# A three-layer field-interaction tower: five passes of layer 0 ahead, three between layer 1's, and an earlier order of weight pieces

### What does this kernel compute?

```
e = stack([tbl_f[ids[:, f]] for f in range(39)], axis=1)      # (512, 39, 32), f32
hidden = e
for i in range(3):
    z = einsum('bmd,bnd->bmnd', e, hidden).reshape(B, -1, 32)   # products of fields and hidden rows
    cur = relu(einsum('bcd,co->bod', z, W[i]) + b[i])           # 200 outputs
    hidden, direct = (cur[:, :100], cur[:, 100:]) if i != 2 else (cur, cur)
    finals.append(direct)
h = concat([sum(concat(finals, axis=1), axis=-1), dense_ctx], axis=1)
h = relu(h @ W_top1 + b_top1); h = relu(h @ W_top2 + b_top2); y = h @ W_top3
```

### What was edited?

Layer 0 leads by five passes, and its last three stand between the first passes of layer 1. The second pass is no longer cut in two. Two pieces of layer 1's weights are loaded by ScalarE ahead of the pairs of chunk 0 and split before the first products; the third is loaded by SyncE behind the pairs of chunk 1 and split behind the second pass. ScalarE issues the store of chunk 2's rows, behind its second conversion. The stores of chunks 6 and 7 come behind the first loads of layer 1.

```diff
-LEAD = CHUNKS
+LEAD = 5
 PASSES = [(0, c) for c in range(LEAD)]
 for chunk in range(CHUNKS):
     PASSES.append((1, chunk))
     if chunk + LEAD < CHUNKS:
         PASSES.append((0, chunk + LEAD))
...
-HALVED = (0, 1, LAST)
+HALVED = (0, LAST)
...
-LO_FIRST = (END_UNIT[0] - 1,)
-SPLIT_BEHIND = {FIRST_UNIT[PASS_OF[1, 0]] - 1 + n: FIRST_PIECE[1] + n for n in range(EARLY_PIECES, LAYER_PIECES)}
-SPLIT_BEHIND |= {1 + n: FIRST_PIECE[1] + n for n in range(EARLY_PIECES)}
+LO_FIRST = (END_UNIT[0] - 1, END_UNIT[1] - 1)
+SPLIT_BEHIND = {FIRST_UNIT[PASS_OF[1, 0]] - 1 + n: FIRST_PIECE[1] + n for n in range(EARLY_PIECES + 1, LAYER_PIECES)}
+SPLIT_BEHIND |= {END_UNIT[1] - 1: FIRST_PIECE[1] + EARLY_PIECES}
...
         # SyncE (store_x now takes the engine that issues it)
-            store_x(0)
-            store_x(1)
+            store_x(sp, 0)
+            store_x(sp, 1)
             load_pairs(sp, 1)
-            store_x(2)
-            for c in range(2, CHUNKS):
-                if c + 1 < CHUNKS:
-                    store_x(c + 1)
+            load_raw(sp, FIRST_PIECE[1] + EARLY_PIECES)
+            for c in range(2, LEAD):
+                store_x(sp, c + 1)
                 load_pairs(sp, c)
+            sp.wait_ge(x_stored[0], 16 * GATHERS)
             load_fields(0, 0, 0, UNIT, 0)
             wait_stored(0)
             load_hidden(0, 0, 0)
             load_fields(0, 0, UNIT, FIELD_TILES[0] - UNIT, 1)
-            load_raw(sp, FIRST_PIECE[1] + 2)
             load_raw(sp, FIRST_PIECE[1] + 3)
             load_hidden(0, 1, 2)
             load_fields(0, 1, 0, FIELD_TILES[1], 2)
             load_raw(sp, FIRST_PIECE[1] + 4)
+            for c in range(LEAD + 1, CHUNKS):
+                store_x(sp, c)
...
         # ScalarE
-            load_raw(act, FIRST_PIECE[1])
+            for n in range(EARLY_PIECES):
+                load_raw(act, FIRST_PIECE[1] + n)
             for n in range(W0_PIECES):
                 split_hi(n)
+            split_hi(FIRST_PIECE[1])
             load_pairs(act, 0)
-            for n in range(1, EARLY_PIECES):
-                load_raw(act, FIRST_PIECE[1] + n)
+            split_hi(FIRST_PIECE[1] + 1)
             for k in range(len(UNITS)):
                 make_hi(k)
+                if k == END_UNIT[0] - 1:
+                    store_x(act, 2)
                 if k in SPLIT_BEHIND:
                     split_hi(SPLIT_BEHIND[k])
...
         # VectorE
             for n in range(W0_PIECES):
                 fold(n)
                 split_lo(n)
+            for n in range(EARLY_PIECES):
+                split_lo(FIRST_PIECE[1] + n)
             make_products(0)
             for k in range(len(UNITS)):
                 if k in LO_FIRST:
                     make_lo(k)
-                    split_lo(SPLIT_BEHIND[k])
+                    if k in SPLIT_BEHIND:
+                        split_lo(SPLIT_BEHIND[k])
```

More of the change, by code:

```diff
@@ L279, in load_mirror, with store_x, store @@
                              ).then_inc(mirror_loaded[n], 16)
+        def store_x(engine, c):
+            def store(first, count, row):
+                rows = x_rows[c, row:row + count * GATHER_FIELDS, :].rearrange("f (b d) -> (f b) d", d=DIM)
+                engine.dma_start(rows.rearrange("(q r) d -> r q d", r=GATHER),
+                             gathered[0:GATHER, c, first:first + count]).then_inc(x_stored[c], 16)
+            if c > 0:
+                engine.wait_ge(gathered_chunk[c], 16 * GATHERS)
+                store(0, GATHERS, 0)
+                store(0, REPEATED_GATHERS, FIELDS)
+                return
+            for q in range(GATHERS):
+                engine.wait_ge(gathered_first[q], 16)
+                if q < REPEATED_GATHERS:
+                    first = x_rows[c, q * GATHER_FIELDS, :]
+                    rows = bass.AP(tensor=first.tensor, offset=first.offset,
+                                   ap=[[DIM, GATHER], [FIELDS * CHUNK, 2], [1, DIM]])
+                    engine.dma_start(rows, gathered[0:GATHER, c, q:q + 1].to_broadcast([GATHER, 2, DIM])
+                                 ).then_inc(x_stored[c], 16)
+                else:
+                    store(q, 1, q * GATHER_FIELDS)
         def load_pairs(engine, c):
@@ L310, in _ @@
         def _(sp):
[L311 to L334, removed]
             def load_hidden(g, grid, part):
```

### What did one profiled run look like?

One profiled execution on the slowest core, in us unless ns is written; L12 is line 12 of the kernel. 1 busy time (PEld: TensorE's weight loads), 2 busy tenths in 40 slices (PEclk: granted clock), 3 DMA queues, 4 the chain that ended last, 5 costly groups with the idle time before them and its releaser, 6 DMA issues.

```text
span 395.4 us, 5901 instructions; the slowest of 8 cores (393.3 to 395.4 us)
## 1 busy us (share of the span) xinstructions
PE 350.5 (89%) x2363; PEld 346.2 (88%) x2363; DVE 342.6 (87%) x234; ACT 217.8 (55%) x510; POOL 29.8 (8%) x29
## 2 busy tenths in 40 slices
PE   0046599988999999999999999999999999999992
PEld 0045599987999999999999999999999999999992
DVE  1255699999999999999999999999999999999820
ACT  1133456573647474748374656576576767475720
POOL 4778000000000000000000000000000000000000
PEclk9999599999999999999999999999999999999996
DMA  6394879997749775776758283998566463720000
GB/s 188 68 247 114 234 235 257 283 262 181 183 117 215 199 181 168 194 191 159 194 145 225 64 234 97 233 213 202 142 137 183 96 190 87 225 53 0 2 0 0
DMA packets 24099, 63.20 MB, mean 160 GB/s; under 512 B 7415, under 2 KB 12955, under 8 KB 23969
## 3 DMA queue, kind: packets, MB, share of 16 engines
q1 hardware_dynamic: 20079, 57.49, 56.3%
q10 hardware_dynamic: 3226, 5.03, 4.2%
q0 software_dynamic: 768, 0.32, 0.9%
HBM read 60.66 MB, written 2.17 MB: 159 GB/s over the span
## 4 chain that ended last, share of the span: by engine, by line
PE 73%; DMA 11%; DVE 6%; SPq 3%; POOL 2%; issue 2%; ACT 0%; ACTq 0%
PE mix L677 70%; DMA x_rows<-gathered 6%; DMA hidden<-hidden_rows 3%; DVE z_lo L607 3%; POOL gathered L428 2%; DVE z L593 2%; PE mix L692 2%; DMA gathered<-table,table_rows 1%; SPq L287 1%; DVE w_split L560 1%; SPq L295 1%; DMA all_ids<-ids 1%; SPq L316 1%; PE mix L699 0%; DVE mixed L601 0%
## 5 line engine op out<-in xcount | busy, mean ns | idle before, releaser
L677 PE MATMUL mix<-w_split,z_hi 126*128 126x400 f32 (+2 forms) x1104 | 223.4, 352 | 26.7 <-ACT z_hi L450 26.5
L677 PEld LDWEIGHTS mix<-w_split,z_hi 126*128 126x128 f32 (+2 forms) x1104 | 198.8, 191 | 27.2 <-issue 25.6
L450 ACT ACTIVATE z_hi<-z 126x1792 fp32r<-126x1792 f32 (+5 forms) x91 | 136.8, 1503 | 114.0 <-DVE z L593 114.0
L607 DVE TENSOR_TENSOR z_lo<-z,z_hi 126x1792 fp32r<-126x1792 f32 (+5 forms) x91 | 160.7, 1767 | 0.3 <-ACT z_hi L450 0.3
L593 DVE TENSOR_TENSOR z<-fields,hidden 126x1792 f32<-126x1792 f32 (+3 forms) x81 | 144.5, 1783 | 6.5 <-PE mix L677 5.3
L677 PEld LDWEIGHTS mix<-w_split,z_lo 126*128 126x128 f32 (+2 forms) x1104 | 137.5, 193 | 13.9 <-DVE z_lo L607 13.8
L677 PE MATMUL mix<-w_split,z_lo 126*128 126x200 f32 (+2 forms) x1104 | 139.2, 276 | 10.4 <-DVE z_lo L607 10.4
L495 ACT ACTIVATE mix<-mix,bias 100x32 f32<-100x32 f32 x176 | 45.1, 258 | 0.0
L495 ACT ACTIVATION_READ_ACCUMULATOR mix<-mix,bias 100x1 f32 x176 | 36.3, 206 | 0.0
L457 ACT ACTIVATE copied<-mix 128x400 f32<-128x400 f32 x24 | 12.1, 505 | 40.7 <-PE mix L677 28.6
L593 DVE TENSOR_TENSOR z<-pairs,x_own 117x1792 f32<-117x1792 f32 (+2 forms) x10 | 16.4, 1647 | 18.7 <-DMA pairs<-x_rows 18.7
(11 more groups left out here) (23 smaller groups left out, 17.6 us busy)
## 6 DMA issues: line engine op xcount, KB each, us to landing
fields<-x_rows SPq DMA_DIRECT2D x16, 882.0 KB
fields<-x_rows SPq DMA_DIRECT2D x16, 756.0 KB
fields<-x_rows SPq DMA_DIRECT2D x16, 640.0 KB, 12.9
pairs<-x_rows SPq DMA_DIRECT2D x6, 819.0 KB
hidden<-hidden_rows SPq DMA_DIRECT2D x16, 252.0 KB
w_raw<-w SPq DMA_DIRECT2D x3, 700.0 KB, 15.3
hidden<-hidden_rows SPq DMA_DIRECT2D x16, 128.0 KB, 10.9
w_raw<-w SPq DMA_DIRECT2D x3, 600.0 KB, 14.2
```

Source lines behind the costliest of these rows:

```text
L450: act.activation(z_hi[k % Z_SLOTS][area(k)], z[k % Z_SLOTS][area(k)], ACT.Copy).then_inc(hi_made, 1)
L607: dve.tensor_tensor(z_lo[k % Z_SLOTS][area(k)], z[k % Z_SLOTS][area(k)], z_hi[k % Z_SLOTS][area(k)].bitcast(F32), ALU.subtract).then_inc(l ...
L677: mm = pe.matmul(place[:, b, 0:len(halves) * MIX], part[k % Z_SLOTS][rows, i, P * b:P * (b + 1)], w[layer][rows, halves[0]:halves[-1] + 1, ...
```

### What were the times without the change?

| | before |
|---|---|
| median of 3 runs | 398.5 us |
| the profiled execution, its own time | 397.19 us |
| its span (slowest core) | 395.4 us |
| spans of the 8 cores | 393.3 to 395.4 us |
| TensorE (PE) busy | 350.5 us, 89% |
| VectorE (DVE) busy | 342.6 us, 87% |
| ScalarE (ACT) busy | 217.8 us, 55% |
| moved by DMA | 63.20 MB, mean 160 GB/s |

### Faster or slower?

The kernel now needs 0.64% more time.

The changed kernel takes 401.48 us (median of 6 runs, 400.65 to 402.49) against 398.37 us for the kernel before (6 runs): a ratio of 1.0064 with a 95% interval of 1.0041 to 1.0087. It is slower by about 2.6 us by the ratio and 3.1 us by the medians. The forecast was 389.5 us.

A forecast was written before the change was run, and what follows sets the result against it. TensorE was taken to bound the running pipeline, VectorE close behind, with TensorE waiting for data in the first 100 us. 398.5 - 6 - 2 - 2 + 1 = 389.5 us; 384 to 396 us 8 times in 10.

The forecast's parts named there:

- the first stall: Before layer 0's third pass: TensorE's 6.93 us wait falls to about 1, and the 2.1 us slow restart mostly goes: 6 + 2.
- The step that a lead of five passes costs 1 us of new waiting: At layer 1's start, about 20 us earlier: first fields, hidden rows, two weight pieces come behind five pairs, not eight: 1 us.
- too much volume for the lead: Follow-up theory, turn to layer 1: too many transfers; wait moves to the fields, time stays above 400 us; no chance given.
- The step that the store of chunk 2's rows, issued apart from the pairs of chunk 1, lands at about 30 us: Before the third pass: ScalarE's store leaves about 27.5 us, lands about 30; pairs 2 come about 36, 5 us earlier.
- The step that 2 of the 2.9 us that VectorE costs at the turn are saved: Turn to layer 1, VectorE full: moving one weight split and three layer 0 passes saves 2 of 2.9 us TensorE idle.
- The way to slower: Held store and 700 KB weight piece leave the stall; layer 1's late fields add 4 us: 402 us; slower has chance 0.11.

### Why was the prediction wrong?

The main cause of the measured loss of 2.6 us is a wait for chunk 0's hidden rows, the first result of layer 0 that layer 1 needs, at the turn to layer 1. In the change VectorE waits 2.0 to 4.8 us there on the eight cores; on the slowest, TensorE stands 4.39 us and runs the next matmuls at a lower clock. With only these rows activated and stored right behind the second pass, the ratio to the kernel before fell from 1.0064 to 1.0010 (397.5 us), and, with an earlier store of chunk 2's rows in both kernels, from 1.0068 to 0.9998. That is the whole loss, as far as the intervals can tell. That no gain stood against it has a second cause: the first stall, from which 8 of the 10 us of gain were to come, became shorter only by as much as the work ahead of it became later.

- **The step that a lead of five passes costs 1 us of new waiting.** This step failed. The forecast named the hidden rows among the transfers that must come in behind five pairs, but it did not follow the one dependence that a shorter lead tightens: pass 0's result goes over an activation, a store to DRAM, SyncE's wait and a load back. In the trace of the change the activation waits for the fourth pass's conversion, store and load take 5.22 and 5.64 us, and SyncE issues nothing between 44.9 and 56.0 us, so the transfer engines were busy only 0.46 of the time when they were needed. The cost on the slowest core was 4.39 us of standing, and 1.50 + 0.46 + 0.70 = 2.7 us from the low clock (14 matmuls in 3.31 instead of 1.81 us, the turn in 1.06 instead of 0.60, 14 in 3.50 instead of 2.80), so 7.1 us where 1 was forecast. Layer 1 did not even begin about 20 us earlier, as the forecast had it: its first products came at 61.66 us, 8.5 us ahead of the kernel before. A rival, too much volume for the lead, falls for this kernel: with the hidden rows early, the same transfers ran at 0.96 of the time from 50 to 60 us, and the wait was 0.44 us on that trace's slowest core.
- **The step that the store of chunk 2's rows, issued apart from the pairs of chunk 1, lands at about 30 us, that the pairs of the third pass come 5 us earlier, and that the first stall goes, with the slow matmuls behind it: 6 + 2 us.** This step failed too. On the slowest core the store landed at 34.76 us and not at 30, and the third pass's products began, over the eight cores, at 40.9 us in the mean, against 40.8 before. The 14 matmuls behind the stall took 4.99 us, as before (4.92). With the new beginning alone, all of layer 0 ahead, the kernel ran at 1.0011 of the kernel before (0.9992 to 1.0030): neither gain nor loss. Issuing the store another 8 us earlier, before ScalarE's first conversion, changed its landing on the slowest core by 1 us and the ratio hardly at all (1.0068), so the time of issue was not what held it; what did stays open. Nor would a landing at 30 us have been enough: on core 0 of the change the store landed at 29.64 us and the products began at 36.57, and TensorE still stood 3.67 us, where about 1 was forecast, because the work ahead of the stall had ended at 35.6 us.
- **The step that 2 of the 2.9 us that VectorE costs at the turn are saved.** This held in size: from 80 to 100 us TensorE is idle 0.5 us on the slowest core, against 2.9. Part of it came only beside the new stall: over the eight cores the mean idle time from 70 to 100 us is 3.09 us before and 1.18 in the change, but 1.75 with the hidden rows early, so 1.3 us are saved where TensorE does not stand at the turn.
- **The way to slower** that the forecast named, with a chance of 0.11, had both failures in it, the stall left where it was and layer 1's first transfers late, and put them at 402 us; 401.48 was measured. What it had wrong was the kind of wait: hidden rows, where it said fields. That the number lies so near is in part luck: it had 4 us for the new wait and nothing for the low clock behind it, for the later first matmul or for the shorter first stall.

On the slowest cores of the two traces the terms add up as follows: the first matmul 1.3 us later (26.99 against 25.67), the first stall 2.5 us shorter (4.29 and 0.09 us against 6.93), the turn 4.4 + 2.7 us dearer, the stretch bound by VectorE 2.4 us cheaper, in sum 3.5 us. The point from which TensorE alone carries the chain lies at 88.46 us with three passes of layer 0 (4.10 + 0.44 us each) still ahead, so at 102.1 against 97.93:

```profile
97.93 5.49 PE mix L677 x38
```

That is 4.2 us, of which 0.7 us are left to small waits; the last 1.1 us of the 5.3 between the two executions come behind this point. Why the shorter first stall was no gain: the work ahead of it ended later, by the later start and by a wait of 1.44 us for the first conversion of the undivided second pass; the data came no earlier. Over all eight cores the mean span grew by 3.1 us (394.4 to 397.5), which is nearer to the median run: TensorE's first matmul came 0.3 us later, it stood 2.4 us more from there to 70 us (9.6 against 7.2), its matmuls took 2.1 us more in all, and it stood 1.9 us less from 70 to 110 us. With the hidden rows early the time that it stood up to 70 us is back at 7.2 us, and its busy time is that of the kernel before (350.4 us against 350.9, where the change has 353.0).

That the new beginning and the interleaved order together, with the hidden rows early, only reach the kernel before (1.0010 and 0.9998) and not less, although VectorE's stretch is better, was not taken apart further.

### What carries over to other kernels?

When a later stage is pulled forward, follow the one result that it needs first along its whole way (which engine handles it, behind what in that engine's program order, store, wait, load), before counting bytes: here the volume fitted and one round trip of 11 us did not. A handling "so many units behind" moves in time when units are merged or reordered; it should be tied to the pass that needs it. And an engine that issues transfers in program order and stands in a wait also holds what could have gone out meanwhile (here the transfer engines ran at 0.46 of their time).

### What did the runs show of the hardware that was not expected?

The store of a chunk's hidden rows, 100 KB, took 5.2 us (the change), 3.3 (the change with chunk 2's rows stored 8 us earlier) and 9.2 us (the order of passes alone) until the engine that waits for it could go on; a store of two parts of 39 and 26 KB took 12.5 us when 819 KB of pairs had been issued ahead of it on each of the two issuing engines. The Trainium skill, "DMA: Bandwidth & Descriptors", section "Latency and other measured facts", puts a transfer's fixed cost at about 2 us, mostly the receipt from memory; by that, as an estimate, store and load of the hidden rows would take about 4 us and the time of their data. The trace of the change has 10.9 us, and the measurement decides.

A stall of 4.4 us cost 2.7 us more behind it, since the granted clock fell: its mean from 60 to 70 us is 0.71 of full speed, a mixture of the levels of 1.2 and 2.4 GHz. How long TensorE stands does not alone tell what follows: in the same execution core 5 stood 2.41 us at the turn and took 3.31 us for the next 14 matmuls, and core 6 stood 2.50 us and took 1.81.

In the six timed runs of the change the slowest core was number 1, 7, 5, 3, 4 and 7: the metric takes the worst of eight cores each time, so a wait that is long on one core is enough to set it. Neighbouring cores pull apart: in these runs the two cores of a pair (0 and 1, 2 and 3, 4 and 5, 6 and 7) differ by 3.9 us in the mean and two cores of different pairs by 2.6. In the profiled execution the even-numbered cores take 394.3 to 396.0 us and the odd-numbered ones 399.2 to 400.7, and chunk 2's rows had landed at 29.6 to 32.8 us on the even and at 33.3 to 35.1 on the odd. Why is not shown.
